# Decays in a PSUM bank, sums in three rotating banks, and elementwise work on GpSimd, ahead of a block of fp32 MLPs

## What was changed

The decays are copied into a PSUM bank by ScalarE, and the scans read them there; the backward scan runs over 256 instead of 255 elements from zero instead of from the last one. Denominators and numerators rotate through three banks, and the ratio is cut in two functions. GpSimd takes over the own products of all scans but the first two, the key products and arguments of late batches, the bias on x, the low parts of the first block's weights and the scales of the hidden rows; the mask of the bias row goes from GpSimd to ScalarE. All four engines have a new order in the first stage; the blocks from the second unit on are as before. Only the order on VectorE and GpSimd is shown up to the point where the saturated part begins.

```diff
-        def sums_bank(n):
-            return 2 * (n % 2)
+        def den_bank(n):
+            return (2 * n + 2) % 3
+        def num_bank(n):
+            return 2 * n % 3
+        decay_psum = psum[:, 3, 0:2 * BATCH * CK]
+        def xt_bank(v, c):
+            return (2, 0)[c] if v == 0 else y_bank(v % 2) + c
...
 @block.gpsimd
-            nc.gpsimd.tensor_scalar(b01hi[:], b01hi[:].bitcast(F32), ident[0:3, 1:2], None, ALU.mult)\
-                .then_inc(b01_masked, 1)
+            def arguments(b):
+                pool.wait_ge(k_in[b], 16)
+                nc.gpsimd.tensor_scalar(ek[:, b], kt[:, b], EXP_MAX, None, ALU.min).then_inc(kmin_pool, 1)
+                pool.wait_ge(cols_in, 16)
+                for l in range(2):
+                    for c in range(CK):
+                        ins = nc.gpsimd.tensor_scalar(eu[l][:, b, c], kt[:, b, c], col(COL_U, l * CK + c), EXP_MAX, ALU.add, ALU.min)
+                    ins.then_inc(kmin_pool, 1)
+            def key_values(b):
+                pool.wait_ge(exp_ready, 3 * b + 1)
+                nc.gpsimd.tensor_tensor(ekv[:, b], ek[:, b], kt[:, b], ALU.mult).then_inc(ekv_pool, 1)
+            def own(n):
+                l, b = PAIR[n]
+                pool.wait_ge(exp_ready, 3 * b + 2 + l)
+                pool.wait_ge(num_ps, n - 1)
+                nc.gpsimd.tensor_tensor(euv[:, n % 2], eu[l][:, b], kt[:, b], ALU.mult).then_inc(own_pool, 1)
+            def add_bias(b):
+                pool.wait_ge(b02_in, 16)
+                pool.wait_ge(tanh0_ready, b + 1)
+                ts = slice(b * BTT, (b + 1) * BTT)
+                nc.gpsimd.tensor_tensor(xt1[:, ts], xt1[:, ts], b02b[:].unsqueeze(1).to_broadcast([P, BTT, C]), ALU.add)\
+                    .then_inc(xb2_ready, 1)
+            def w_low(i, j):
+                hi, lo, raw = w_parts(i, j)
+                pool.wait_ge(whi_ready, 4 * i + j + 1)
+                nc.gpsimd.tensor_tensor(lo, raw, hi.bitcast(F32), ALU.subtract).then_inc(wlo_first, 1)
+            def hidden_scale(n):
+                g, t = divmod(n, GTT)
+                pool.wait_ge(arh_ready, n + 1)
+                nc.gpsimd.tensor_scalar(ash[g][:, t:t + 1], amh[g][:, t:t + 1], wsc[:, 1:2], None, ALU.mult).then_inc(ash_ready, 1)
...
+            add_bias(0), add_bias(2), add_bias(3), add_bias(1), bias_row_low()
+            w_low(0, 0), w_low(0, 1), weights_max(), own(2), w_low(0, 2), row_scales(0)
+            key_values(2), row_scales(1), own(3), arguments(3), own(4)
+            hidden_scale(0), hidden_scale(1), w_low(0, 3), hidden_scale(2), key_values(3), own(5)
+            hidden_scale(3), row_scales(2), own(6), own(7), row_scales(3), hidden_scale(4) ... (7)
...
 @block.scalar
+                nc.scalar.activation(b01hi[:], b01hi[:].bitcast(F32), ACT.Copy, scale=ident[0:3, 1:2]).then_inc(b01_masked, 1)
+            def decay_copy():
+                act.wait_ge(decay_ready, 1)
+                nc.scalar.copy(decay_psum, decay).then_inc(decay_copied, 1)
...
 @block.vector
             def forward(n):
-                    d = dcol(decay, l, b, c).to_broadcast([P, T])
+                    d = dcol(decay_psum, l, b, c).to_broadcast([P, T])
...
             def backward(n):
                 for c in range(CK):
-                    d = dcol(decay, l, b, c).to_broadcast([P, T - 1])
+                    d = dcol(decay_psum, l, b, c).to_broadcast([P, T])
                     dve.wait_ge(scaled, CK * n + c + 1)
                     for q in (1, 0):
-                        m = sums[:, n % SCANS, c, q]
-                        back = m[:, 0:T - 1][:, ::-1]
-                        ins = nc.vector.tensor_tensor_scan(back, d, back, m[:, T - 1:T], ALU.mult, ALU.add)
+                        back = sums[:, n % SCANS, c, q][:, ::-1]
+                        ins = nc.vector.tensor_tensor_scan(back, d, back, 0.0, ALU.mult, ALU.add)
...
+            def reciprocals(n):
+                b, dst, e = ratio_parts(n)
                 dve.wait_ge(r0_ready, n + 1)
+                nc.vector.scalar_tensor_tensor(dst, psum[:, den_bank(n)], DEN_MIN, e, ALU.max, ALU.mult).then_inc(den_taken, 1)
                 dve.wait_ge(den_taken, n + 1)
-                step(nc.vector.scalar_tensor_tensor(dst, dst, 2.0, e, ALU.subtract, ALU.mult))
+                nc.vector.scalar_tensor_tensor(dst, dst, 2.0, e, ALU.subtract, ALU.mult).then_inc(rec_ready, 1)
+            def make_ratio(n):
+                b, dst, e = ratio_parts(n)
                 dve.wait_ge(num_ps, n + 1)
+                dve.wait_ge(rec_ready, n + 1)
+                nc.vector.scalar_tensor_tensor(dst, psum[:, num_bank(n)], ofac[:, b:b + 1], dst, ALU.mult, ALU.mult).then_inc(ratio_ready, 1)
...
-                nc.vector.tensor_scalar(ash[g][:, t:t + 1], a, wsc[:, 1:2], None, ALU.mult)
...
             def x1(n):
+                dve.wait_ge(xb2_ready, n // BTT + 1)
+                dve.wait_ge(ash_ready, n + 1)
...
             def x_low(v, c):
+                if v == 1:
+                    dve.wait_ge(x_split, c + 1)
+                    src = psum[:, xt_bank(v, c)]
...
 @block.vector, the new order
+            arguments(0), arguments(1), condition_sum(), own(0), key_values(0), decays(), key_values(1), own(1)
+            forward(0), w0_max(0), backward(0), w0_max(1), forward(1), forward(2), reciprocals(0), backward(1), backward(2)
+            w0_scales(), make_ratio(0), arguments(2), w0_quantised(0), gate_and_quantise(0) ...
...
 @block.tensor
             def sum_num(n):
+                if n >= 1:
+                    pe.wait_ge(den_taken, n)
```

More of the change, by code:

```diff
@@ L242, in _ @@
                     n = 4 * i + j
-                    if n >= 2:
-                        sp.wait_ge(wlo_ready, n - 1)
+                    if 2 <= n < 6:
+                        sp.wait_ge(wlo_first, n - 1)
+                    elif n >= 6:
+                        sp.wait_ge(wlo_ready, n - 5)
                     src = w1[i, :, j] if j < CK else w2[i, :, j - CK]
@@ L267, in _, with bias_row_low, weights_max @@
-            nc.gpsimd.partition_all_reduce(wmaxa, wmax, P, RMAX).then_inc(wmax_all, 1)
+            def bias_row_low():
+                pool.wait_ge(b01_masked, 1)
+                nc.gpsimd.tensor_tensor(b01r[:], b01hi[:].bitcast(F32), b01in[:], ALU.subtract).then_inc(b01_ready, 1)
+            def weights_max():
+                pool.wait_ge(wmax_part, 2)
+                nc.gpsimd.partition_all_reduce(wmaxa, wmax, P, RMAX).then_inc(wmax_all, 1)
+            def arguments(b):
[6 more added lines that the diff above has]
+                    ins.then_inc(kmin_pool, 1)
@@ L281, in row_scales @@
                 nc.gpsimd.tensor_scalar(asx[g][:, ts], amx[g][:, ts], wsc[:, 0:1], None, ALU.mult).then_inc(rows_ready, 1)
-            pool.wait_ge(wrec_ready, 1)
-            for b in range(BATCH):
-                row_scales(b)
+            add_bias(0)
+            add_bias(2)
+            add_bias(3)
+            add_bias(1)
+            bias_row_low()
+            w_low(0, 0)
+            w_low(0, 1)
+            weights_max()
+            own(2)
+            w_low(0, 2)
+            row_scales(0)
+            key_values(2)
+            row_scales(1)
+            own(3)
+            arguments(3)
+            own(4)
+            hidden_scale(0)
+            hidden_scale(1)
+            w_low(0, 3)
+            hidden_scale(2)
+            key_values(3)
+            own(5)
+            hidden_scale(3)
+            row_scales(2)
+            own(6)
+            own(7)
+            row_scales(3)
+            hidden_scale(4)
+            hidden_scale(5)
+            hidden_scale(6)
+            hidden_scale(7)
         @block.scalar
@@ L294, in exps @@
                 for n, m in enumerate((ek, eu[0], eu[1])):
-                    act.wait_ge(kmin_ready, 3 * b + n + 1)
+                    if b == BATCH - 1:
+                        act.wait_ge(kmin_pool, n + 1)
+                    else:
+                        act.wait_ge(kmin_ready, 3 * b + n + 1)
                     nc.scalar.activation(m[:, b], m[:, b], ACT.Exp).then_inc(exp_ready, 1)
@@ L321, in seed @@
                 act.wait_ge(den_ps, n + 1)
-                act.wait_ge(own_ready, n + 1)
-                nc.scalar.activation(e, psum[:, sums_bank(n) + 1], ACT.Relu, bias=denmin[:, 0:1]).then_inc(seed_step, 1)
+                if n < 2:
+                    act.wait_ge(own_ready, n + 1)
+                else:
+                    act.wait_ge(own_pool, n - 1)
+                nc.scalar.activation(e, psum[:, den_bank(n)], ACT.Relu, bias=denmin[:, 0:1]).then_inc(seed_step, 1)
                 act.wait_ge(seed_step, 2 * n + 1)
@@ L387, in x_full, with x_high, x_copy @@
                     if d == 0:
-                        nc.scalar.copy(dst[:, c], psum[:, y_bank(g) + c]).then_inc(x_ready, 1)
+                        nc.scalar.copy(dst[:, c], src).then_inc(x_ready, 1)
                     else:
```

(244 more changed lines are left out.)

39 lines of the change are left out of this document (17 added, 22 removed).

## The program it belongs to

```python
def bi_wkv(r, k, v, w, u, time_emb):          # here k = v = fside, T = 256 steps, 256 channels, 4 batches
    tf = sigmoid(sum(time_emb, -1))
    decay = exp(-exp(w)) * (0.5 + 0.5 * tf)
    ek = exp(minimum(k, 30.0)); ekv = ek * v
    nf, df = scan(a * decay + ekv_t), scan(b * decay + ek_t)                # forward
    nb, db = the same scans, reversed
    euk = exp(minimum(u + k, 30.0))
    num, den = nf + nb - ekv + euk * v, df + db - ek + euk
    return sigmoid(r) * (num / maximum(den, 1e-8)) * (0.8 + 0.2 * tf)
x = x + ffn_8bit(bi_wkv(x, k, k, w0, u0, cond), W1, B1, W2, B2)             # row-wise quantised, tanh gelu
y = bi_wkv(x, k, k, w1, u1, cond)
for i in range(6):
    y = gelu(y @ W1[i].T + b1[i]) @ W2[i].T + b2[i] + y
    if i < 5: y = layernorm(y, g[i], b[i])
out = x + y
```

## Baseline

| | us |
|---|---|
| time, median of 3 runs | 413.01 (412.56 to 413.53) |
| the profiled execution, its time / its span | 412.84 / 411.0 |
| busy: TensorE / VectorE / ScalarE / GpSimd | 352.4 / 297.5 / 266.4 / 17.1 |
| VectorE, arguments of the last batch (L576 and four L581) | 0.41 and 1.14 |
| VectorE, hidden scale (L634), mean of one | 0.205 |
| VectorE, a forward scan (L538, L539), mean of one | 0.673, 0.665 |
| mean granted TensorE clock | 0.974 of full speed |

### One profiled run, no edit

One profiled execution on the slowest core, in us unless ns is written; L12 is line 12 of the kernel. 1 busy time (PEld: TensorE's weight loads), 2 busy tenths in 40 slices (PEclk: granted clock), 3 DMA queues, 4 the chain that ended last, 5 costly groups with the idle time before them and its releaser, 6 DMA issues.

```text
span 411.0 us, 5141 instructions
## 1 busy us (share of the span) xinstructions
PE 352.4 (86%) x1800; PEld 287.4 (70%) x1800; DVE 297.5 (72%) x639; ACT 266.4 (65%) x379; POOL 17.1 (4%) x31
## 2 busy tenths in 40 slices
PE   0008778669899998799999999999999999999995
PEld 0008544557667886688888888888888888888883
DVE  4999999999994684695866668494766759484423
ACT  6358759939899576465774847566684856557441
POOL 1700210010100000000000000000000000000000
PEclk9999959959999999999999999999999999999999
DMA  7700000000330003302011111102011110000101
GB/s 236 306 0 0 2 1 0 2 1 2 102 104 0 0 3 102 102 18 86 2 54 49 53 51 50 53 0 86 18 52 53 51 53 0 1 2 0 53 0 51
DMA packets 7487, 18.47 MB, mean 45 GB/s; under 512 B 803, under 2 KB 4131, under 8 KB 7206
## 3 DMA queue, kind: packets, MB, share of 16 engines
q1 hardware_dynamic: 7168, 17.96, 13.0%
q10 hardware_dynamic: 294, 0.19, 0.3%
HBM read 17.10 MB, written 1.05 MB: 44 GB/s over the span
## 4 chain that ended last, share of the span: by engine, by line
PE 66%; DVE 27%; issue 3%; DMA 3%; ACT 1%; DVEq 0%; SPq 0%; ACTq 0%
PE psum L972 30%; PE psum L987 30%; DVE sums L557 5%; DVE sums L538 2%; PE psum L998 2%; DVE sums L539 2%; PE psum L1011 2%; DMA kt<-k_ch_dram 1%; DVE small L631 1%; DVE xn L570 1%; DMA stage<-w_dram 1%; DVE w1s L660 1%; DVE small L593 1%; DVE xn L568 1%; DVE xn L572 1%
## 5 line engine op out<-in xcount | busy, mean ns | idle before, releaser
L373 ACT ACTIVATE gs<-psum,cols 128x512 f32<-128x512 f32 x96 | 66.1, 689 | 92.2 <-PE psum L972 92.0
L987 PE MATMUL psum<-h_hi,w2s 128*128 128x512 f32 x384 | 118.9, 391 | 3.9 <-DVE h_lo L673 3.9
L972 PE MATMUL psum<-xt_hi,w1s 128*128 128x512 f32 x384 | 120.6, 395 | 0.0
L673 DVE TENSOR_TENSOR h_lo<-gs,h_hi 128x512 fp32r<-128x512 f32 x96 | 66.1, 688 | 45.5 <-ACT h_hi L381 44.1
L987 PEld LDWEIGHTS psum<-h_hi,w2s 128*128 128x128 f32 x384 | 71.6, 188 | 19.4 <-DVE h_lo L673 4.8
L972 PEld LDWEIGHTS psum<-xt_hi,w1s 128*128 128x128 f32 x384 | 70.3, 188 | 13.6 <-issue 0.2
L972 PE MATMUL psum<-xt_lo,w1s 128*128 128x512 f32 x192 | 74.9, 390 | 0.0
L987 PE MATMUL psum<-h_lo,w2s 128*128 128x512 f32 x192 | 74.8, 390 | 0.0
L381 ACT CAST h_hi<-gs 128x512 fp32r<-128x512 f32 x96 | 59.4, 622 | 2.8
L888 PE MATMUL psum<-ident,eu 128*128 128x128 f32 x64 | 16.1, 341 | 39.1 <-DVE sums L557 38.9
L972 PEld LDWEIGHTS psum<-xt_lo,w1s 128*128 128x128 f32 x192 | 36.0, 188 | 7.6
(11 more groups left out here) (112 smaller groups left out, 429.3 us busy)
## 6 DMA issues: line engine op xcount, KB each, us to landing
stage<-w_dram SPq DMA_DIRECT2D x24, 512.0 KB, 3.8
w0raw<-w_dram SPq DMA_DIRECT2D x2, 1024.0 KB, 11.0
kt<-k_ch_dram SPq DMA_DIRECT2D x4, 256.0 KB, 6.0
x_tok<-x_tok_dram SPq DMA_DIRECT2D x1, 1024.0 KB, 8.9
out_dram<-xn SPq DMA_DIRECT2D x8, 128.0 KB, 1.8
condb<-cond_dram ACTq DMA_DIRECT2D x1, 128.0 KB, 5.6
b02b<-b_dram SPq DMA_DIRECT2D x1, 128.0 KB, 8.8
cols<-cols_dram ACTq DMA_DIRECT2D x1, 44.0 KB, 3.0
```

The lines of the kernel that those rows point to most:

```text
L373: nc.scalar.activation(gs[:, n % RING], psum[:, n % 2], ACT.Gelu, bias=col(COL_B1, (u // 2) * HK + m)).then_inc(g_ready, 1)
L673: nc.vector.tensor_tensor(h_lo[:, n % RING], gs[:, n % RING], h_hi[:, n % RING].bitcast(F32), ALU.subtract).then_inc(hlo_ready, 1)
L972: mm = nc.tensor.matmul(psum[:, n % 2], w1s[i % 2][:, c, part, m * P:(m + 1) * P], x[g][:, c], start=(c == 0 and part == 0 and x is xt_hi) ...
L987: mm = nc.tensor.matmul(psum[:, y_bank(g) + c], w2s[i % 2][:, k, part, c * P:(c + 1) * P], h[:, n % RING], start=(k == 0 and part == 0 and ...
```

## Expected

VectorE was taken to set the pace until about 120 us, then TensorE. From 413.0 us, 18 of relief came off, and 5 of collisions and 4 without slack went back on: 404 us, 8 times in 10 between 397 and 410.

## Measured

Run time went down by 1.2%.

The changed kernel takes 409.15 us (408.12 to 409.37) against 412.8 us; the ratio is 0.9883 with a 95% interval of 0.9855 to 0.991, so 4.8 us (3.7 to 6.0) are gained. The profiled execution took 409.18 us, its span is 407.4 us.

The account below looks back on a forecast made before the run.

Parts of the forecast that it names:

- what bounds the stage: First stage: VectorE sets the pace until about 120 us, then TensorE is full; the gain is that saturated work's earlier start.
- the gross relief, 18 us: VectorE, first stage: products, low parts, bias, arguments and backward scans leave or shorten, 18 us in all before deductions.
- The 2 us expected of the backward scans: VectorE's 32 backward scans: without a start value, their 729 ns falls to about the forward scans' 0.67 us.
- GpSimd's new work: Work added on GpSimd: about 35 us, argued from 2.36 us per 1024 elements a partition.
- 5 us of collisions with GpSimd: VectorE instructions with two SBUF operands are held up by GpSimd's; few expected with decays in PSUM, costing some 5 us.
- the slow key product of the kernel before: VectorE's key product of about 2.8 us, said to be slow beside GpSimd's 5.15 us instruction; evidence for the collisions.
- 4 us that find no slack: TensorE has only 8.7 us idle from 70 to 90 us, so another 4 us of the gain are lost.
- TensorE's chain through ScalarE: TensorE's waits through ScalarE, which stay after the change; part of the reason given for the 4 us lost.
- The way to the other side: GpSimd holds VectorE, late products and scans stall TensorE: 20 us return, near 416 us; slower by over 0.2%: 0.10.

## Afterwards

### Why the prediction was right, and where it was too large

**The main cause.** The kernel gains 4.8 us (ratio 0.9883) because elementwise work left VectorE, which sets the pace of the first stage: the saturated fp32 blocks begin at 107.08 instead of 111.93 us. With that work put back on VectorE and all else left as changed, the kernel took 416.58 us, ratio 1.0069, 7.7 us more; VectorE's full stretch lasted some 7 us longer there, and some 3 us of TensorE's low clock came on top in the profiled execution. And the work can lie on GpSimd only because the scans read their decays from PSUM: with the decays read from SBUF the changed kernel took 419.18 us, ratio 1.0137, 10.5 us more, as GpSimd then held up the scans.

**Right: what bounds the stage, and the direction.** The forecast was a gain of 9 us, from VectorE's relief up to where TensorE is full. The side and the mechanism hold; the size is about half, and 409.15 us lies near the upper end of the range of 397 to 410 us.

**Right within 1 us: the gross relief, 18 us.** VectorE's busy time over the whole execution fell by 13.2 us, from 297.5 to 284.3, and 5.5 us of holding up hide in it, so about 18.7 us left. The 2 us expected of the backward scans came: 32 times 62 ns. GpSimd's new work was forecast at 35 us and took 35.0, partly by luck: 2.36 us per 1024 elements, the rate that was named, gives 27 us for its 11,776 elements a partition, and dearer arguments (6.4 us for 1536 elements) and eight small scales (3.7 us) make up most of the rest.

**Right in size: 5 us of collisions with GpSimd.** The second reciprocal step grew by 3.1 us, the rounding of the 8-bit weights by 2.1 and the quantisation of x by 0.3: 5.5 us. The argument for it had a slip: the slow key product of the kernel before was held by GpSimd's second instruction (15.42 to 17.78 us, 2.36 us), not by the 5.15 us one, which had ended at 15.33 us. And it looked only at instructions of VectorE with two SBUF operands, while the rounding and the quantisation have a single one beside constants or a column and make up 2.4 of the 5.5 us: one rounding took 2.85 us beside GpSimd's low part and 0.69 us alone. The Trainium skill, "SBUF — State Buffer", section "Who interferes with whom", says that an instruction of VectorE with two SBUF inputs contends with a GpSimd instruction that reads SBUF, and that one with at most one SBUF input does not, unless it runs in a mode that uses both ports of VectorE. For the scans the traces agree (0.6 us each from PSUM beside GpSimd, 8.79 us for four from SBUF beside it); in which mode the rounding ran, no row says.

**Too small: 4 us that find no slack.** This is the term that was mis-sized. Of the 13.2 us that VectorE was really relieved of, 4.8 arrived, so 8.4 were lost where 4 were forecast, and not only for the reason given, TensorE's chain through ScalarE. Two costs were not seen. First, GpSimd stands still 6.5 us before and 6.75 us behind its max over the partitions. In the kernel before, that fell into GpSimd's idle time; now the own product, the third low part and the row scales of the first quantised batch queue behind it, the row scales come at 42.95 instead of 37.4 us, and the large instructions fall on VectorE's. With the max left out, and so both gaps, the kernel was 3.6 us faster. Second, TensorE waits 2.62 and 1.52 us for GpSimd ahead of the 8-bit tiles, and its granted clock is 0.53 from 50 to 70 us, where the kernel before had 0.74. Pairs of matmuls took 1.03 us, near 1.2 GHz, in all four hidden tiles ahead of the first 8-bit output, where the kernel before had three of the four at 0.60 us, and VectorE waited 3.82 us for that output. With 27 matmuls that nobody reads put into the idle time, the kernel was 3.5 us faster. With both, 7.0 us faster, 402.6 us, which is more than the missing 4.2 us of the forecast. The two are linked, since TensorE's waits were for GpSimd's late work: with the max alone left out the granted clock was 0.66. What the chain through ScalarE took for itself was not measured. The Trainium skill, "GPSIMD Engine Reference", section "Instruction dispatch", gives about 6 us for the first call to a freshly loaded kernel on GpSimd, with no instruction of its own in the profile. The two gaps, 6.5 and 6.75 us, are of about that length, and they went with the max; that they are such loads, no row of the trace says.

**The way to the other side** was that GpSimd holds VectorE for over half of its added 35 us. It did not, because the scans were out of its way; the run with the decays in SBUF, at 419.18 us, is close to that case (416 us was forecast for it): VectorE was busy for 295.8 us there instead of 284.3.

### What to carry to other kernels

Work moved from VectorE to GpSimd paid here because the long VectorE instructions beside it, the scans, read one operand from PSUM; with both in SBUF the kernel was slower than before the move. Put such an operand into PSUM first, and look in the trace which VectorE rows grew. On an in-order engine that was idle so far, look for standstills that cost nothing before, such as those around a cross-partition reduction: new work queues behind them, and with it small instructions that others wait for. Such late work can leave TensorE idle and then slow on a chain that becomes the next to bind, so compare its granted clock by stage before and after.

### What the runs showed of the hardware

GpSimd had a gap of 6.5 us ahead of its max over the partitions and one of 6.75 us between it and the next elementwise instruction, both without a row of their own; with a plain copy in its place there was none. GpSimd took 2.36 us for 1024 elements on 3 partitions and 2.33 us on 128. A scan with one column as an operand, repeated over all elements, was held by GpSimd when that column lay in SBUF (898 ns a backward scan on average against 667). An instruction with a single SBUF input could be held too: the rounding of the 8-bit weights took 2.85 us beside GpSimd and 0.69 us alone. A backward scan from the constant zero over 256 elements took 62 ns less than one from a column of SBUF over 255. Identity matmuls in TensorE's idle time raised the granted clock of 50 to 70 us from 0.53 to 0.83 and shortened the kernel by 3.5 us.
